# Attention and experts on one core: slot product from PSUM, rows in quarters, setup reordered, residual added by VectorE

## The edit

In `attend`:
- the residual of the attention is no longer summed by TensorE in PSUM and copied out by ScalarE; TensorE only turns the output, and VectorE adds it to `x_all` in place
- the base of each expert's slots is summed by TensorE into the rank's PSUM bank, and VectorE multiplies from PSUM; `slot_at` goes
- rows are loaded in quarters (four heads) with one semaphore each, two quarters behind the same holds
- GpSimd's `crosses` is cut in two; the second part follows the last line part in slot 3
- the split of the expert weights goes into iterations `NB` (ScalarE) and `NB+1` (VectorE)

In `setup` the loads of W1, W2 and W3 go to the start of SyncE's program in `attend`; the modulation comes before the decay; the zeroes are stored from ScalarE's queue; the decay's cut goes to GpSimd in iteration -4. In `experts` the load of `gate_row` is issued in the second ring of tiles.

```diff
@@ setup, gpsimd
-                step(nc.gpsimd.memset(zero_rows[:], 0.0))
-                for par in range(2):
-                    for kq, half in ((0, 1), (1, 0)):
-                        ...
-                        pool.dma_start(main...).then_inc(v["zeros_stored"], 16)
+                nc.gpsimd.memset(zero_rows[:], 0.0).then_inc(zeros_ok, 1)
...
-                pool.wait_ge(exp_ok, 1)
-                nc.gpsimd.affine_select(out=decay[:], in_=decay[:], compare_op=ALU.is_gt, ...).then_inc(setup_done, 1)
-                pool.wait_ge(setup_done, 1)
@@ setup, scalar
-                act.wait_ge(arg_ok, 1)
-                nc.scalar.activation(v["line_decay"][:], v["line_decay"][:], ACT.Exp, scale=line_log[:]).then_inc(act_step, 1)
-                nc.scalar.activation(decay[:], decay[:], ACT.Exp).then_inc(exp_ok, 1)
+                act.wait_ge(zeros_ok, 1)
+                for par in range(2):
+                    for kq, half in ((0, 1), (1, 0)):
...
+                        act.dma_start(main...).then_inc(v["zeros_stored"], 16)
                 act.wait_ge(ld_v, 64)
                 act.wait_ge(rows_ok, 1)
...
                 act.dma_start(v["mod_rows"], v["modr"][:]).then_inc(v["mod_stored"], 16)
+                act.wait_ge(columns_ok, 2)
+                nc.scalar.activation(v["line_decay"][:], v["line_decay"][:], ACT.Exp, scale=line_log[:])
+                act.wait_ge(arg_ok, 1)
+                nc.scalar.activation(decay[:], decay[:], ACT.Exp).then_inc(exp_ok, 1)
+                act.wait_ge(exp_ok, 1)
+                act.wait_ge(v["zeros_stored"], 16 * 4)
@@ setup, vector
+                dve.wait_ge(mod_ok, 1)
+                step(nc.vector.tensor_copy(mod[:], tC[:, 0:6 * NB].rearrange("p (m b) -> p m b", b=NB)))
...
                 dve.wait_ge(cols_ok, 1)
                 dve.wait_ge(columns_ok, 1)
...
                     last = nc.vector.tensor_scalar(decay[:, h, :], dist[:], ez[:, h:h + 1], None, ALU.mult)
                 last.then_inc(arg_ok, 1)
-                dve.wait_ge(mod_ok, 1)
-                step(nc.vector.tensor_copy(mod[:], tC[:, 0:6 * NB].rearrange("p (m b) -> p m b", b=NB)))
@@ attend, sync, load_rows
-                    heads = slice(8 * half, 8 * half + 8)
...
-                    done = rows_loaded[half].sem
...
+                    for quarter in (2 * half, 2 * half + 1):
+                        heads = slice(4 * quarter, 4 * quarter + 4)
+                        done = rows_loaded[quarter].sem
+                        sp.dma_start(KT[par][0:TOP, heads, :], kq_rows[par][0, :, heads, :]).then_inc(done, 16)
+                        sp.dma_start(QF[par][0:RAW0, heads, :], kq_rows[par][1, 0:RAW0, heads, :]).then_inc(done, 16)
+                        sp.dma_start(QI[par][RAW0:TOP, heads, :], kq_rows[par][1, RAW0:TOP, heads, :]).then_inc(done, 16)
@@ attend, tensor
-                    if p % 4 == 0:
-                        wait(pe, rows_loaded[p // 4], b)
+                    if p % 2 == 0:
+                        wait(pe, rows_loaded[p // 2], b)
...
-                            nc.tensor.matmul(B[:, blk], ident[:], x_all[:, span(jb * T + t * P, P)], start=True, stop=False)
-                            last = nc.tensor.matmul(B[:, blk], yT[:, blk], ident[:], start=False, stop=True)
+                            last = nc.tensor.transpose(B[:, blk], yT[:, blk], ident[:])
...
+                        nc.tensor.matmul(B[:, 0:NT * E].rearrange("p (t e) -> p t e", t=NT), ident[:],
+                                         v["ebase"][:].unsqueeze(1).broadcast_to([P, NT, E]), start=False, stop=False)
@@ attend, vector
+                        if b == NB + 1:
+                            weights_rest(p)
...
-                        nc.vector.tensor_tensor(slot_at[:], B[...], v["ebase"][...], ALU.add).then_inc(used["rank"].sem, 1)
+                        nc.vector.tensor_tensor(slot_pick[:], hot[:], B[...].broadcast_to([P, NT, 2, E]), ALU.mult)\
+                          .then_inc(used["rank"].sem, 1)
...
-                        nc.vector.tensor_tensor(slot_pick[:], hot[:], slot_at[...], ALU.mult).then_inc(route_step.sem, 1)
...
                     if p == 7 and live(b - 1):
+                        wait(dve, ready["res"], jb)
+                        rows = x_all[:, span(jb * T, T)]
+                        nc.vector.tensor_tensor(rows, rows, bank[BANK["res"]][:, 0:T], ALU.add).then_inc(used["res"].sem, 1)
                         wait(dve, used["res"], jb)
...
-                for e in range(E):
-                    dve.wait_ge(w_high, e + 1)
-                    nc.vector.tensor_tensor(w_lo[:, e, :], w_lo[:, e, :].bitcast(fp32), w_hi[:, e, :].bitcast(fp32), ALU.subtract)
@@ attend, scalar
-                    elif name == "res":
-                        nc.scalar.activation(x_all[:, span(jb * T, T)], B[:, 0:T], ACT.Copy).then_inc(done, 1)
...
+                        if b == NB:
+                            weights_first(p)
@@ attend, gpsimd
                         if p == 2 and live(b + 3):
-                            crosses(b + 3)
+                            outer_products(b + 3)
                         if p == 3 and live(b + 2):
...
+                        if p == 3 and live(b + 3):
+                            crosses(b + 3)
@@ experts, scalar
-                act.dma_start(gate_row[:]..., v["mod_rows"]...broadcast_to([P, NB, D])).then_inc(gates_loaded, 16)
...
+                        if (i, r) == (1, 0):
+                            act.dma_start(gate_row[:]..., v["mod_rows"]...broadcast_to([P, NB, D])).then_inc(gates_loaded, 16)
```

More of the change, by code:

```diff
@@ L218, in setup @@
         az_ok, ln_ok, arg_ok, exp_ok = (sem(n) for n in ("az_ok", "ln_ok", "arg_ok", "exp_ok"))
-        dve_step, act_step, setup_done = sem("dve_step"), sem("act_step"), sem("setup_done")
+        dve_step, act_step = sem("dve_step"), sem("act_step")
+        zeros_ok = sem("zeros_ok")
         gates_ok, rows_ok, columns_ok, out_bias_ok = sem("gates_ok"), sem("rows_ok"), sem("columns_ok"), sem("out_bias_ok")
@@ L232, in _ @@
                     sp.dma_start(v["x_all"][:, n * k * D:(n + 1) * k * D].rearrange("p (n d) -> p n d", d=D), xd[:, n * k:(n + 1) * k, :]).then_inc(ld_x, 16)
[L233 to L236, removed]
                 sp.wait_ge(ld_x, 128)
@@ L281, in _ @@
                 step(nc.gpsimd.tensor_copy(v["identb"][:], ident[:]))
-                step(nc.gpsimd.memset(zero_rows[:], 0.0))
-                for par in range(2):
-                    for kq, half in ((0, 1), (1, 0)):
-                        main = v["kq_rows"][par][kq, 0:RAW0].rearrange("(s r) h t -> r h s t", s=NS)[DH:NM]
-                        pool.dma_start(main.rearrange("r h s t -> (r h) s t")[:, :, half * P:half * P + P],
-                                       zero_rows[0:6 * H].unsqueeze(1).broadcast_to([6 * H, NS, P])).then_inc(v["zeros_stored"], 16)
+                nc.gpsimd.memset(zero_rows[:], 0.0).then_inc(zeros_ok, 1)
                 ones_pair = 0x3F803F80
@@ L293, in _ @@
                     step(nc.gpsimd.memset(v["VP"][m][:, :, :, DH:DH + 1], 1.0))
-                pool.wait_ge(exp_ok, 1)
-                nc.gpsimd.affine_select(out=decay[:], in_=decay[:], compare_op=ALU.is_gt, fill=0.0, base=0,
-                                        pattern=[[0, H], [1, P]], channel_multiplier=-1).then_inc(setup_done, 1)
-                pool.wait_ge(setup_done, 1)
             @block.tensor
@@ L310, in _ @@
                 last.then_inc(wT_ok, 1)
+                pe.wait_ge(silu_ok, 1)
+                for m in range(6):
+                    last = nc.tensor.matmul(tC[:, m * NB:(m + 1) * NB], wmod_sb[:, m * D:(m + 1) * D], silu_c[:],
+                                            start=True, stop=True)
+                last.then_inc(mod_ok, 1)
                 pe.wait_ge(az_ok, 2)
@@ L316, in _ @@
                                  start=True, stop=True).then_inc(columns_ok, 1)
+                pe.wait_ge(gates_ok, 1)
+                nc.tensor.transpose(tA[0:NB, 0:D], mod[:, 5, :], ident[:]).then_inc(rows_ok, 1)
                 pe.wait_ge(columns_ok, 2)
                 nc.tensor.matmul(tD[:, 4:5], v["w_outT"][:], bias_v[:], start=True, stop=True).then_inc(out_bias_ok, 1)
[L319 to L325, removed]
             @block.scalar
@@ L342, in _ @@
                 nc.scalar.activation(lz[:], ez[:], ACT.Ln, bias=1.0).then_inc(ln_ok, 1)
-                act.wait_ge(arg_ok, 1)
-                nc.scalar.activation(v["line_decay"][:], v["line_decay"][:], ACT.Exp, scale=line_log[:]).then_inc(act_step, 1)
-                nc.scalar.activation(decay[:], decay[:], ACT.Exp).then_inc(exp_ok, 1)
+                act.wait_ge(zeros_ok, 1)
+                for par in range(2):
+                    for kq, half in ((0, 1), (1, 0)):
+                        main = v["kq_rows"][par][kq, 0:RAW0].rearrange("(s r) h t -> r h s t", s=NS)[DH:NM]
+                        act.dma_start(main.rearrange("r h s t -> (r h) s t")[:, :, half * P:half * P + P],
```

(80 more changed lines are left out.)

## The program it belongs to

```python
mod = (silu(c) @ wmod).reshape(32, 6, 1, 128); sa, ca, ga, sb, cb, gb = ...
ga, gb = sign(ga) * max(|ga|, 0.25), sign(gb) * max(|gb|, 0.25)
h = layernorm(x) * (1 + ca) + sa
q, k, v = split(h @ w_qkv.T + b_qkv)
incidence = einsum('bqhp,bkhp->bhqk', read_lines(h), J @ write_lines(h))
bias = incidence * sigmoid(decay_logits) ** (q - k) * (q > k) * bias_scale
attn = softmax(where(k > q, -inf, q @ k.T / sqrt(8) + bias))
x = x + ga * ((attn @ v) @ w_out.T + b_out)
h = layernorm(x) * (1 + cb) + sb
top_vals, top_idx = top_k(h @ Wg, 2); probs = softmax(top_vals)
out = sum over the two experts e of probs_e * ((silu(h @ W1[e]) * (h @ W2[e])) @ W3[e])
x = x + gb * out
```

## The kernel as it stood

| | before |
|---|---|
| median of 3 runs | 1242.65 us |
| profiled execution, own time / span of its trace | 1247.23 us / 1245.4 us |
| busy over the span: TensorE / VectorE / ScalarE / GpSimd | 996.9 / 909.1 / 716.2 / 815.0 us |
| busy in the 300 us from 400 to 700: TensorE / VectorE / ScalarE / GpSimd | 269.1 / 267.8 / 216.3 / 241.2 us |
| sum into scores, VectorE, 128x512 from PSUM, one | 691 ns |
| copy of the residual, ScalarE, 128x256 from PSUM, one | 379 ns |
| TensorE waiting for `xg` rows, its first work in `experts` | at 948.1 us |

### Its profile

The page is one execution under the profiler, slowest core; times in us unless marked ns, Lnnn a source line. Parts: engine busy times, 40 slices in busy tenths (PEclk is TensorE's granted clock), DMA queues, the critical chain, the costliest instruction groups (busy, mean ns, idle before and its releaser), DMA issues. The chain is left out here.

```text
span 1245.4 us, 30939 instructions
## 1 busy us (share of the span) xinstructions
PE 996.9 (80%) x9409; PEld 783.2 (63%) x9409; DVE 909.1 (73%) x2318; ACT 716.2 (58%) x1612; POOL 815.0 (65%) x1381
## 2 busy tenths in 40 slices
PE   2348888989898989998898989887725888888767
PEld 2236667766677767776777767766524777777653
DVE  6347888878898899889988998888644454444437
ACT  3326676767767776767776777764433444444430
POOL 6676667877787878787787878773351555555440
PEclk9999999999999999999999999999956999999988
DMA  9056565565656565656656565654113222222229
GB/s 284 29 147 161 135 163 146 157 163 133 178 139 176 142 174 146 169 149 163 158 150 167 154 165 142 176 136 130 35 43 118 77 69 73 73 74 76 67 83 352
DMA packets 206097, 170.44 MB, mean 137 GB/s; under 512 B 56944, under 2 KB 183408, under 8 KB 205808
## 3 DMA queue, kind: packets, MB, share of 16 engines
q1 hardware_dynamic: 194400, 143.21, 43.3%
q0 software_dynamic: 8704, 18.04, 4.7%
q10 hardware_dynamic: 2832, 7.20, 1.5%
HBM read 90.81 MB, written 76.78 MB: 135 GB/s over the span
## 5 line engine op out<-in xcount | busy, mean ns | idle before, releaser
L1033 ACT ACTIVATE PT<-sc 128x768 f32<-128x768 f32 x256 | 206.7, 807 | 234.7 <-DVE sc L794 224.8
L806 DVE TENSOR_REDUCE peak<-pre 128x6 f32<-128x768 f32 x256 | 243.6, 952 | 88.4 <-PE pre L646 82.3
L1542 POOL DMA_INDIRECT yab<-y_out,xt x136 | 131.4, 966 | 143.3 <-DVE y_out L1488 106.8
L794 DVE TENSOR_TENSOR sc<-sc,tt 128x512 f32<-128x512 f32 x256 | 176.8, 691 | 17.2 <-PE sc L633 16.1
L1223 POOL DMA_INDIRECT xg<-stage,slot_i x128 | 130.6, 1020 | 76.8 <-DVE stage L894 46.0
L827 DVE TENSOR_TENSOR tt<-inc,decay 128x512 f32<-128x512 f32 x256 | 174.2, 681 | 0.3 <-PE inc L620 0.3
L631 PE MATMUL sc<-queries,KT 128*128 128x256 bf16 x512 | 142.1, 278 | 34.5 <-ACT PT L1033 24.9
L644 PE MATMUL pre<-KT,queries 120*128 120x128 bf16 x512 | 115.7, 226 | 58.3 <-DMA QI<-kq_rows 52.8
L646 PE MATMUL pre<-causal,identb 128*128 128x256 bf16 x512 | 143.2, 280 | 0.0
L645 PE MATMUL pre<-KT,queries 120*128 120x256 bf16 x512 | 141.9, 277 | 0.0
L633 PE MATMUL sc<-identb,causal 128*128 128x256 bf16 x512 | 140.7, 275 | 0.0
(11 more groups left out here) (263 smaller groups left out, 2824.1 us busy)
## 6 DMA issues: line engine op xcount, KB each, us to landing
KT<-kq_rows SPq DMA_DIRECT2D x64, 480.0 KB
queries<-kq_rows SPq DMA_DIRECT2D x64, 336.0 KB
kq_rows<-dim_part SPq DMA_DIRECT2D x64, 192.0 KB, 3.0
kq_rows<-line_part SPq DMA_DIRECT2D x64, 144.0 KB
QI<-kq_rows SPq DMA_DIRECT2D x64, 144.0 KB
xt<-xg SPq DMA_DIRECT2D x136, 65.0 KB
kq_rows<-dim_part SPq DMA_DIRECT2D x64, 128.0 KB, 2.8
kq_rows<-line_part SPq DMA_DIRECT2D x64, 96.0 KB
```

The costliest lines, as they stand in the source:

```text
L794: nc.vector.tensor_tensor(diag, diag, tt[p % 2][:], ALU.add).then_inc(added.sem, 1)
L806: nc.vector.reduce_max(peak[half][:, i:i + 2, 0:3], pre[:, :, 0:3 * P].rearrange("p n (g k) -> p n g k", g=3), AX.X)\
L1033: nc.scalar.activation(PT[p % 4][:], sc[:, :, 0:3 * P], ACT.Exp).then_inc(exped.sem, 1)
L1542: nc.gpsimd.indirect_dma_start(yab, bass.IndirectOffsetOnAxis(xt[r][:, D:D + 1].bitcast(i32), 0), y_out[r % 8][:], None).then_inc(y_sent[r ...
```

## Expected

No single engine was taken to set the pipeline's pace, TensorE and VectorE each being about 90% busy. Gains of 16 + 3 + 4.5 + 4 + 1, about 28 us, gave 1214 us, range 1199 to 1231 us.

## Timing with the edit

The kernel now needs 5.0% less time.

The changed kernel takes 1180.8 us (median of 4 runs, 1178.9 to 1181.1) against 1242.4 us of the kernel before beside it: ratio 0.950, 95% interval 0.948 to 0.953. That is 61.5 us less, twice the 28 us that were forecast.

The account below looks back on a forecast made before the run.

Parts of the forecast that it names:

- the count of the batch pipeline: Batch pipeline: of a net 1.4 us a batch taken off TensorE, 0.5 us counts, 16 us over 32 batches.
- the wait goes nearly whole: Batch pipeline: TensorE's wait for rows from DRAM, 16.7 us in 16 batches, was expected to go nearly whole.
- The residual's move: Batch pipeline: dropping the identity product frees TensorE 0.8 us a batch; the addition costs VectorE 0.4 us.
- The rival of the prediction: Batch pipeline: VectorE's cost and delayed transfers outweigh 12 us of serial gain, ending at 1255 us; slower had chance 0.03.
- more transfers would delay stores and peaks: Rival's part, batch pipeline: twice as many row transfers on one queue cost 0.5 us a batch, 16 us.
- VectorE's addition would cost time: Rival's part: VectorE paces the batch pipeline, so its 0.25 us a batch costs 8 us in 32 batches.
- The serial parts: Outside the pipeline: setup 3 us, weight split 4.5, first rows without the gates' load ahead 4, drain's residual chain 1.
- setup: End of setup: decay's cut, 2.0 us on GpSimd, leaves and the decay comes somewhat earlier, 3 us gained.
- the drain: Drain of the pipeline: the shorter residual chain may give 1 us.

## Afterwards

### Why the prediction was right in kind and wrong in size

**The step that failed** is the count of the batch pipeline: "0.5 us a batch of the net 1.4 us: 16 us over 32 batches". The stretch from first to last sum into scores gave 47.8 us, 1.5 us a batch, and loading the rows in quarters alone gave 56.6 us there, 1.7 to 1.8 us a batch. The whole kernel moved from 1242.4 to 1180.8 us, ratio 0.950, where 1214 us with a range from 1199 was forecast. Two things were wrong in that step: a wait was priced by the engines' mean shares, and a stall of VectorE behind GpSimd, the larger part of the gain, was not in the sum at all.

**The main cause is the loading of key and query rows in quarters in place of halves.** Put alone into the kernel before, it took 1186.5 us, ratio 0.9535, which is 58 us where the whole change gives 61.5. Taken alone out of the changed kernel, it left 1261.2 us, slower than before. TensorE's wait for rows fell from 16.7 us in 16 batches to 0.1 us; that the wait goes nearly whole was forecast and came true. The rows themselves came hardly faster: by the packets in the traces, a half was complete 6.2 to 6.3 us after its first issue before, 6.2 to 6.6 us after, and 5.5 to 6.2 us with the quarters alone (medians). But the first two slots of prescores now need only the first half of those packets, which were in about 3.0 to 3.3 us after the first issue.

The parts do not add up to the whole. The quarters alone gave 56.6 us from first to last sum, and the stretches before and behind it gave 13.5 us, 70 us together. With all of the change the stretch from first to last sum was 8.8 us longer than with the quarters alone (one trace each), so the other edits in the pipeline cost time rather than saved it.

**Why it was worth 1.7 us a batch and not 0.5:**
- The wait counted by its slot, not by the share. I took about one third of what TensorE gained, since two engines near 90% busy seemed to leave no more. But those shares are averages over the eight slots of a batch. Over batches 3 to 28 of the trace before, TensorE waited 0.44 us a batch for rows in slot 1 and 0.81 us at the start of slot 5. In slot 1 the slot's length follows the wait one for one (slope 1.03, correlation 0.96 over 26 batches), and with quarters alone slots 0 and 1 together came down from 6.75 to 6.20 us (slot 1 by 0.79 us, while slot 0 grew by 0.24). Slot 5 gave only 0.23 us: with the rows there, TensorE still stands idle for 0.49 us, for other things. Together that is 0.8 us a batch.
- A second stall hung on the first, and gave 1.0 us a batch. GpSimd does not wait for rows: in the kernel before and with quarters alone it starts its last line part 8.64 and 8.66 us after VectorE's sum into the scores of slot 1, while slots 1 and 2 together took 6.49 and 5.70 us. So each late half put VectorE behind GpSimd. In slot 3 VectorE's `slot_pick` (the product that picks each token's slot), 0.18 us of work on two SBUF inputs, or the small `eg` (an addition of 1) behind it then fell onto a GpSimd instruction of 1.64 us and was held until that ended. The two took 1.52 us together before. The trace before shows it batch by batch: where slot 1 took 3.85 us or less (4 batches), slot 3 took 3.1 to 3.2 us; where slot 1 took 3.91 to 4.44 us (20 batches), it took 4.3 to 4.6 us; two batches with over 5 us in slot 1 had 3.5 and 3.6 us. With quarters alone, GpSimd's instruction starts 0.77 us later against VectorE, `eg` is no longer held, `slot_pick` takes 0.25 us on average, and slot 3 went from 4.20 to 3.19 us, with the code of that slot unchanged. Its signs, means of 655 and 866 ns for 32 and 2 elements per partition, stood in the view of VectorE that I had read.

**The slot product from PSUM and the cut of GpSimd's crosses gave nothing once the quarters were there.** With both put back the kernel took 1179.8 us. With the slot product alone put back it took 1190.2 us, as the cut brings the line part forward onto `slot_pick` (810 ns). So the product from PSUM mends what the cut would cost. By that run alone, the slot product would look like a cause. Nor is the stall wholly gone in the changed kernel: `eg` took 568 ns there on average, and 158 ns with both put back.

**The residual's move was forecast as a gain and was none.** It frees 0.8 us of TensorE and costs VectorE 0.42 us in slot 7. That slot became 0.13 us longer, and with the residual put back the kernel took 1175.4 us. TensorE's freed time lay where it was not what came last: in the changed kernel it stands idle for 0.7 us a batch behind slot 7, until the load of the row maxima has landed, where it hardly waited before (11.4 us against 0.3 us in 400 us). The same mistake in the other direction as above: time was valued by the engine's share, not by the slot.

**The rival of the prediction** had two parts. That more transfers would delay stores and peaks did not come to pass: the first scores of a batch follow the issue of the peaks' load by 2.4 us before, after and with quarters alone, and the largest store of key and query rows landed 3.0 us after its issue before, 2.6 us with quarters alone and 2.4 us after. That VectorE's addition would cost time is what the residual's run points to, with some 4 us where the rival had 8.

**The serial parts were right in sum**: 12.5 us were counted for setup, drain, weight split and gates' load. The traces show 4.2 + 1.2 + 8.8 us less 0.7 us, 13.5 us, and the kernel with only the new setup, weight split and gates' load took 10.7 us less than before by the medians and 12 us by the ratio (0.990). Within the sum, setup gave more than its 3 us, and the drain gave nothing of the 1 us forecast.

**Not settled:** why the halves with the rest of the change (26.65 us a batch) are slower than with the pipeline of before (25.48). The slot times fit that VectorE, no longer held in slot 3 (3.11 us), reaches slot 5 earlier and waits there (4.06 us), and the waits pull the clock down for 58 us. Which of the three parts put back together does it was not tried.

### What to carry to other kernels

Price a wait by the slot or stage in which it stands, not by the engines' mean busy share: here one of two waits counted whole and the other for little more than a quarter. Look in the groups of small instructions for means out of all proportion to their size: they are held, and they may come free when something else moves the engines against each other. When a transfer serves several steps, give the first step a part and a semaphore of its own, even if the whole comes no sooner.

### What the runs showed of the hardware

- A VectorE multiply of 32 elements per partition with both inputs in SBUF took 0.18 us alone and up to 1.68 us where it met a GpSimd `tensor_tensor` of 1.64 us. With one input in PSUM it took 0.18 to 0.19 us in all 32 batches. The two-element `eg`, an addition of a constant to one SBUF input, was held too: 0.16 us alone and up to 1.4 us.
- Waits of up to 2.9 us for rows, in a kernel whose TensorE is 85% busy, went along with 15 drops of the granted clock from 2.4 to 1.2 GHz, 58 us in all, each with an idle stretch of 1.7 to 2.9 us just before or at its start; 13 other idle stretches of that length had no drop. In the kernel before there were two drops, one of them with no such stretch.
- Row packets of 4096 bytes took 247 ns on average (400 to 700 us, before), packets of 2048 bytes 105 ns (after), 17% more per second, yet a half's rows were complete 6.2 to 6.6 us after the first issue, against 6.2 to 6.3 us.
